# Cross-attention on eight cores: the sums of the exponentials of heads 1 and 3 on VectorE in the first six groups

### What is the reference?

```python
# x: (32, 512, 640), ctx: (32, 77, 1024); 20 heads of 32
q, k, v = heads(x @ wq), heads(ctx @ wk), heads(ctx @ wv)
s = einsum('bhqd,bhkd->bhqk', q, k) / sqrt(32)
p = softmax(s, axis=-1)
o = merge(einsum('bhqk,bhkd->bhqd', p, v))
out = o @ wo + bias + x
```

### What was edited?

In groups 0 to 5 the exponentials of heads 1 and 3 are issued without an accumulator. Ahead of the reciprocal of such a head, VectorE sums the stored exponentials of the four tiles with one reduction, and waits for its end by a semaphore of its own. Heads 0 and 2, and all heads from group 6 on, are as before.

```diff
@@ cross_attention
+        sums_ready = sem("sums_ready")
+        def summed_by_vector(n, h):
+
+            return n < O_BEHIND and h % 2 == 1
@@ scalar: exps(n, h)
                     for t in range(QT):
+                        summed = {} if summed_by_vector(n, h) else {"accum_out": sums[:, n % 2, h, t:t + 1]}
                         last = nc.scalar.activation(tiles_of(h)[:, t, :], bank(h)[:, t * N_TXT:(t + 1) * N_TXT],
-                                                    ACT.Exp, bias=neg_max[:, n % 2, h, t:t + 1],
-                                                    accum_out=sums[:, n % 2, h, t:t + 1])
+                                                    ACT.Exp, bias=neg_max[:, n % 2, h, t:t + 1], **summed)
                     last.then_inc(exp_done, 1)
@@ vector: reciprocals(n, h)
                     dve.wait_ge(exp_done, HG * n + h + 1)
+                    if summed_by_vector(n, h):
+                        nc.vector.tensor_reduce(sums[:, n % 2, h, :], tiles_of(h), AX.X, ALU.add).then_inc(sums_ready, 1)
+                        dve.wait_ge(sums_ready, HG // 2 * n + h // 2 + 1)
                     nc.vector.reciprocal(rsum[:, n % 2, h, :], sums[:, n % 2, h, :]).then_inc(rsum_ready, 1)
```

### What did one profiled run look like?

The page is one execution under the profiler, slowest core; times in us unless marked ns, Lnnn a source line. Parts: engine busy times, 40 slices in busy tenths (PEclk is TensorE's granted clock), DMA queues, the critical chain, the costliest instruction groups (busy, mean ns, idle before and its releaser), DMA issues.

```text
span 236.4 us, 4949 instructions; the slowest of 8 cores (232.8 to 236.4 us)
## 1 busy us (share of the span) xinstructions
PE 226.0 (96%) x1646; PEld 172.6 (73%) x1646; DVE 154.1 (65%) x332; ACT 157.9 (67%) x748; POOL 95.0 (40%) x143
## 2 busy tenths in 40 slices
PE   7699999799998999999999999999999999999984
PEld 2699988788777566866866866867767768667753
DVE  0474571577779879866868976856756757767315
ACT  2465684969967978967878866857758658648110
POOL 2003305744564343428546537336235245265100
PEclk9799999979999999999999999999999999999999
DMA  5999996035444785646765546346436346455315
GB/s 131 266 313 298 316 291 211 5 82 125 96 112 114 227 209 155 167 125 174 241 205 175 147 120 175 93 137 167 107 112 163 95 128 162 120 155 144 97 67 222
DMA packets 21905, 38.10 MB, mean 161 GB/s; under 512 B 2600, under 2 KB 9496, under 8 KB 21880
## 3 DMA queue, kind: packets, MB, share of 16 engines
q1 hardware_dynamic: 17746, 25.98, 40.3%
q0 software_dynamic: 3232, 10.49, 14.4%
q10 hardware_dynamic: 902, 1.32, 1.8%
HBM read 18.96 MB, written 5.24 MB: 102 GB/s over the span
## 4 chain that ended last, share of the span: by engine, by line
PE 67%; DMA 11%; DVE 7%; ACT 6%; SPq 3%; issue 1%; POOL 1%; ACTq 1%
PE bank L683 26%; PE bank L727 25%; PE bank L699 8%; PE bank L714 7%; DMA x_raw<-x 5%; ACT probs L448 5%; DMA weights_raw<-wk 5%; DVE x_split L525 2%; DVE turned L544 2%; SPq L296 2%; DMA probs_t<-turned 1%; DVE x_raw L566 1%; POOL probs L364 1%; PE bank L652 1%; SPq L225 1%
## 5 line engine op out<-in xcount | busy, mean ns | idle before, releaser
L448 ACT ACTIVATE probs<-bank,neg_max 128x77 f32<-128x77 f32 x320 | 100.8, 365 | 20.9 <-DVE neg_max L530 20.8
L364 POOL TENSOR_TENSOR probs<-probs,rsum 128x308 f32<-128x308 f32 x80 | 58.9, 736 | 93.3 <-DVE rsum L536 92.6
L448 ACT ACTIVATION_READ_ACCUMULATOR probs<-bank,neg_max 128x1 f32 x320 | 78.4, 245 | 0.0
L683 PE MATMUL bank<-x_split,wq_split 128*128 128x512 f32 x300 | 75.5, 404 | 0.7 <-DVE v_turned L549 0.5
L544 DVE STREAM_TRANSPOSE turned<-probs 128x384 f32<-128x384 f32 x80 | 55.2, 692 | 25.2 <-POOL probs L364 25.0
L727 PE MATMUL bank<-o_t,wo_split 128*128 128x512 f32 x300 | 71.4, 392 | 0.0
L683 PEld LDWEIGHTS bank<-x_split,wq_split 128*128 128x128 f32 x300 | 56.0, 192 | 15.3 <-DVE v_turned L549 1.4
L727 PEld LDWEIGHTS bank<-o_t,wo_split 128*128 128x128 f32 x300 | 55.9, 188 | 13.6 <-issue 1.7
L530 DVE TENSOR_REDUCE neg_max<-bank 128x4 f32<-128x308 f32 x80 | 32.5, 469 | 13.8 <-PE bank L699 13.8
L464 ACT ACTIVATE o_t<-bank 128x512 fp32r<-128x512 f32 x20 | 12.4, 618 | 31.7 <-PE bank L714 31.7
L699 PEld LDWEIGHTS bank<-keys,queries 32*128 32x128 f32 x640 | 19.7, 186 | 15.3 <-issue 14.5
(11 more groups left out here) (31 smaller groups left out, 116.1 us busy)
## 6 DMA issues: line engine op xcount, KB each, us to landing
probs_t<-turned SPq DMA_DIRECT2D x78, 156.0 KB
tile_out<-x POOLq DMA_DIRECT2D x15, 256.0 KB, 3.4
out<-tile_out POOLq DMA_DIRECT2D x15, 256.0 KB, 2.4
weights_raw<-wk SPq DMA_DIRECT2D x8, 320.0 KB, 9.3
x_raw<-x SPq DMA_DIRECT2D x10, 256.0 KB, 11.2
x_raw<-x POOLq DMA_DIRECT2D x10, 256.0 KB, 3.3
weights_raw<-wq SPq DMA_DIRECT2D x5, 320.0 KB, 11.5
wo_raw<-wo SPq DMA_DIRECT2D x5, 320.0 KB, 3.8
```

Source lines behind the costliest of these rows:

```text
L364: nc.gpsimd.tensor_tensor(tiles_of(h), tiles_of(h), rsum[:, n % 2, h, :].unsqueeze(2).to_broadcast([P, QT, N_TXT]), ALU.mult).then_inc(pro ...
L448: last = nc.scalar.activation(tiles_of(h)[:, t, :], bank(h)[:, t * N_TXT:(t + 1) * N_TXT], ACT.Exp, bias=neg_max[:, n % 2, h, t:t + 1], ac ...
L683: last = nc.tensor.matmul(bank_of("Q", n), wq_s[:, w, c, g * P:(g + 1) * P], x_s[:, b % 2, a, c, :], start=c == 0 and i == 0, stop=c == CC ...
```

### How long did it take before?

| | before |
|---|---|
| time, median of 3 runs (us) | 238.97 (238.48 to 239.79) |
| profiled execution: time, span of its slowest core (us) | 238.22, 236.4 |
| spans of the 8 cores (us) | 232.8 to 236.4 |
| busy: TensorE, VectorE, ScalarE, GpSimd (us) | 226.0, 154.1, 157.9, 95.0 |
| exponentials L448, 320: busy (us), mean (ns) | 100.8, 365 |
| their accumulator reads, 320: busy (us), mean (ns) | 78.4, 245 |
| maxima L530, 80: busy (us), mean (ns) | 32.5, 469 |
| chain of waits: share of TensorE, DMA, VectorE, ScalarE | 67%, 11%, 7%, 6% |

### Did it help?

Change in run time: +2.0%.

The changed kernel takes 246.37 us (median of 4 runs, 242.38 to 251.5), beside 239.38 us before on the same chip. The ratio is 1.0202, 95% interval [1.0134, 1.0269]: about 2% slower. The ratios here leave out executions in which one die ran at a lower clock, so that two of the changed kernel remain (242.38 and 245.93 us) and a run without others gets no ratio; the medians keep them all. The profiled execution took 245.93 us.

What follows compares the result with a forecast made beforehand. The softmax ring, with waits running through VectorE, was taken to hold TensorE until about 79 us. Group terms of -0.3, +0.6, +0.6, +0.6 and +0.1 gave +1.6 us, perhaps +1.3: 240.4 us, 8 in 10 between 238.9 and 241.7.

Steps and rivals of the forecast that it cites:

- +1.6 us, perhaps +1.3: Softmax ring up to 79 us: summed loss over groups 0 to 4; +1.3 if group 1 has slack against TensorE.
- what group 0 gains: Group 0, where head 3 is waited for too: -0.8 us saved on ScalarE, +0.5 us paid on VectorE, -0.3 us.
- nothing is lost behind the ring: After 79.25 us TensorE works without a gap, so the ring's loss or gain by 79 us is kept to the end.
- The direction: Until about 79 us the softmax ring, its waits running through VectorE, holds TensorE; slower by over 0.5%: chance 0.57.
- The price of a sum: VectorE, per summed head: 0.4 us for the 128x308 reduction plus 0.1 us wait before the reciprocal, 0.5 us.
- The shares of the heads: VectorE's chain: head 1 gets back 0.4 us and pays 0.5, so +0.1; head 3 pays the full 0.5.
- The strongest way to the other side: If TensorE's two waits for exponentials set the pace, 0.8 us saved each: 1.5 us sooner, about 237.5 us; no separate chance.

### Why was the prediction wrong?

The main cause of the measured 2% is that VectorE's sums of heads 1 and 3 stand in series in the softmax ring of the first groups (maxima, exponentials, sums and reciprocals, normalising, transposes, then the next group's maxima). Its length is counted here from the first maximum of group 0 to the last of group 5. Adding the sums alone, with every accumulator kept, made the ring 5.0 us longer (44.1 to 49.1 us) and the kernel 3.6% slower, ratio 1.0361 [1.0271, 1.0452]. Dropping the accumulators alone, with these sums left out, made the ring 1.5 us shorter and left the time as it was, 0.9999 [0.995, 1.0047]. Both together, the change, make the ring 3.1 us longer.

The forecast summed up +1.6 us, perhaps +1.3, and took 240.4 us; a ratio of 1.0202 on 238.97 us is 243.8 us. Two of its steps failed: what group 0 gains, and that nothing is lost behind the ring. The steps that held come first.

**The direction was right, and in the main the bound.** The forecast said that VectorE's path through transposes, reciprocals and maxima sets the pace up to some 79 us, and that the change makes it longer. It gets longer. But ScalarE stands in the ring too: the chain of waits before the change, from 60 to 85 us, has 40% VectorE, 20% ScalarE's exponentials and 11% GpSimd's products.

**The price of a sum was right.** Forecast: 0.4 us for the reduction and 0.1 us for the wait; measured: 0.5 us per sum. In the chain of waits a sum and its reciprocal ahead of head 3's normalising take 0.37 + 0.02 + 0.19 us, where the reciprocal alone took 0.07 us: 0.51 us more. The Trainium skill says in "VectorE: DVE Perf Modes", section "The perf-mode tier table", that tensor_reduce has a 1x program only, whatever the memory. The rows agree: the sums, read from SBUF, have a median of 473 ns in the changed kernel, and the maxima of the same shape, read from PSUM, 468 ns.

**The shares of the heads were right.** Forecast: head 3 pays its sum in full, 0.5 us per group; head 1 gets back 0.4 us and pays 0.5, so it costs 0.1. With head 3 alone summed the ring was 2.6 us longer in five groups, 0.52 each; head 1 makes the other 0.5 us, 0.1 per group.

**The first step that failed is group 0: "-0.8 + 0.5 = -0.3".** Group 0 was credited with all that ScalarE saves, because TensorE's next scores wait for the last exponential there. Measured: group 0 costs some 0.5 us like the others. With group 0 left as before the change the ring was 0.5 us shorter, not 0.3 us longer. The chain of waits shows who took the credit. Before, core 4, from the scores of group 0 to the maxima of group 1 (start us, us, what):

```profile
40.08 1.10 PE bank L699 x32
...
46.10 0.19 DVE rsum L536
...
46.36 0.71 POOL probs L364
...
47.10 0.70 DVE turned L544
47.80 0.07 DVE rsum L536
...
47.93 0.71 POOL probs L364
...
48.67 0.71 DVE turned L544
49.38 0.37 DVE neg_max L530
```

After, the same core and stretch:

```profile
39.07 1.10 PE bank L707 x32
...
43.20 0.48 DVE sums L542
...
43.70 0.19 DVE rsum L544
...
43.96 0.71 POOL probs L369
44.67 0.69 POOL v_split L364
45.36 0.67 POOL probs L369
...
46.05 0.71 DVE turned L552
46.76 0.37 DVE sums L542
...
47.15 0.19 DVE rsum L544
...
47.41 0.71 POOL probs L369
...
48.15 0.70 DVE turned L552
48.85 0.37 DVE neg_max L535
```

Count from the scores. GpSimd's product of head 2 begins after 46.36 - 40.08 = 6.28 us before and 45.36 - 39.07 = 6.29 us after. Before, it waited for ScalarE (the exponentials, then the reciprocal at 46.10). After, the exponentials of head 2 are done earlier (its reciprocal begins after 5.65 us instead of 6.02), but GpSimd still has the product of head 1, held up by VectorE's sum, and a split of the values, so head 2 begins no earlier. From there on only head 3's sum is left to see, and the maxima of group 1 begin after 9.78 us instead of 9.30. TensorE's next scores do begin earlier, after 7.0 us instead of 7.7, but VectorE reaches their maxima later.

With this term put right, some 0.5 us and not -0.3, the forecast's +1.6 us becomes about +2.4. That fits a core that nothing else disturbed: core 4 reached its scores of group 5 after 45.3 us instead of 42.7, counted from those of group 0: +2.6, and +2.6 also at its end. It does not reach the 2% of the slowest core: 2.4 us are 1.0%.

**The second step that failed is "From there on TensorE works without a gap".** The forecast put the path behind the ring at nothing. On some cores it cost more than the ring. The values product of group 7 waits for a move of turned probabilities that had next to no slack before the change (the product began up to 0.4 us late, on three cores). In the changed kernel's profile it waited 3.6 us on core 1, 2.5 us on core 2 and 2.0 us on core 5, the three longest spans. On cores 1 and 2 TensorE's clock fell right after that wait. Core 2, in stretches of 4 us (length, busy us, granted clock, DMA share, GB/s):

```profile
120.00:124.00 4.00, 1.70 (x8) 1.00 0.71 202
124.00:128.00 4.00, 3.85 (x42) 0.62 0.78 240
128.00:132.00 4.00, 4.00 (x11) 0.52 0.18 50
132.00:136.00 4.00, 4.00 (x19) 1.00 0.44 133
```

From that product to its end core 2 took 119.9 us and core 1 118.5 us, where core 4, and core 5 with its clock at 1.00, took 116.9 us. So the slowest core of that execution lost 2.6 us in the ring, 2.5 us waiting and 3.0 us behind the wait, where the clock was lower. These 8.1 us are the difference between its 204.6 us from first scores to end and the 196.2 to 197.4 us of the cores before the change.

Since the time is that of the slowest core, such a wait on one core is the kernel's. It is not the main cause of the 2%: with the last weight chunk and the loads of x moved out of its way no core had this wait, the ring was still 47.3 us, and the kernel took 240.6 us, 1.6% more than before. The same wait stood on two cores (1.2 and 1.8 us) when only the accumulators were dropped, with a ring shorter than before. So it goes with where the transfers fall, as moving two of them took it away, and not with the length of the ring alone.

**The strongest way to the other side did not come.** TensorE's two waits for exponentials, 2.0 us before, were each to give back 0.8 us if ScalarE set the pace. They were 2.2 us after on the slowest core, and went from 2.5 to 2.1 us on core 4. With the accumulators dropped and no sums they did fall, to 0.9 us on core 4, and still the ring was only 0.3 us per group shorter.

What stays open is how the 2.0%, with its interval from 1.3%, divides in executions without a trace. The ring accounts for 2.6 us on an undisturbed core, 1.1% of 239 us. With the wait of group 7 gone, 1.6% remained, but in that profile one of the two slowest cores began its scores late and the other lost some 3 us to a later move and a lower clock behind it. No run has the ring without any such loss on all eight cores.

### What carries over to other kernels?

An engine that looks idle for a third of the time can still be the one that a ring waits for: work moved onto it is paid in full where it stands in the ring, and work taken from its neighbour returns only as much as the engines behind that neighbour can use. Before crediting a saving, follow it through the queue of every engine to the next shared wait, as work already queued there may take it. And where eight cores are timed by the slowest, a transfer without slack on any of them should be priced too, with the lower clock that can follow the wait: here 2.5 us of waiting cost 5.5.

### What did the runs show of the hardware?

An exponential of 128x77 without its accumulator read starts 0.21 us after the one before it, with it 0.30 us. The timeline of the changed kernel, core 2, shows four without reads in one row; with 0.34 us for the last one, (0.98 - 0.34) / 3 = 0.21:

```profile
42.69 0.98 ACT L454 ACTIVATE probs<-bank,neg_max 128x77 f32<-128x77 f32 x4
```

With the longer ring TensorE's clock also fell for a while near 74 us. Before, core 4, in stretches of 4 us (length, busy us, granted clock, DMA share, GB/s):

```profile
70.00:74.00 4.00, 2.75 (x47) 1.00 0.55 158
74.00:78.00 4.00, 4.00 (x23) 1.00 0.51 161
```

After, core 7:

```profile
70.00:74.00 4.00, 2.34 (x34) 0.88 0.84 226
74.00:78.00 4.00, 4.00 (x24) 0.50 0.27 48
78.00:82.00 4.00, 4.00 (x18) 0.77 0.77 228
```

TensorE stood idle 1.7 us of the first stretch instead of 1.3, and then worked at 1.2 GHz instead of 2.4 for a while. Seven of eight cores show such a fall there after the change, none before (then one core had a fall near 50 us, and a ring of 45.0 us); with the sums alone it is seven as well, and with neither sums nor accumulators none. Idle time alone does not settle it: core 1, busy for 2.32 us of the first stretch, kept 1.00. On the two cores where it lasted longest the scores of group 5 began 46.3 us after those of group 0; on the five with a shorter one, and on the one without, 45.2 to 45.3 us. Up to there the short fall was thus hidden by the ring, and the long one cost 1 us.

In the changed kernel's profiled execution the granted clock was also 0.81 on all eight cores between 20 and 36 us, ahead of the ring, where it was 1.00 before the change and 1.00 again on all cores in five of the six later profiled executions of nearly the same code. The change doesn't act there. The first scores began at 38.7 to 39.8 us in that execution, and at 36.2 to 39.2 us in the one with the weight chunk and the loads moved; up to 1 us or so of the measured difference may come from it, which was not tested.
